# A vision tower on eight cores: token projection streamed by contraction chunk, positions added by a selection matmul, first weight fold moved behind the scores

**Trace summary.** One profiled execution on the slowest core, in us unless ns is written; L12 is line 12 of the kernel. 1 busy time (PEld: TensorE's weight loads), 2 busy tenths in 40 slices (PEclk: granted clock), 3 DMA queues, 4 the chain that ended last, 5 costly groups with the idle time before them and its releaser, 6 DMA issues.

```text
span 123.5 us, 1989 instructions; the slowest of 8 cores (110.9 to 123.5 us)
## 1 busy us (share of the span) xinstructions
PE 98.0 (79%) x568; PEld 71.2 (58%) x568; DVE 53.9 (44%) x154; ACT 49.1 (40%) x98; POOL 47.1 (38%) x74
## 2 busy tenths in 40 slices
PE   2879169999840699980099999999799997999990
PEld 3756046866620588950055474555479796677770
DVE  5015174455099666899869330112129533000002
ACT  0000008688901977799997621010000240622210
POOL 7930441153894999999699000000002200000000
PEclk9999955999998559996555555555555569999999
DMA  3997999979926800945500000000000010000002
GB/s 24 256 231 144 288 325 362 229 128 307 167 61 168 173 0 0 223 122 142 197 3 0 0 0 0 0 0 0 0 5 0 1 1 0 0 0 8 0 0 96
DMA packets 6544, 11.30 MB, mean 92 GB/s; under 512 B 1669, under 2 KB 5030, under 8 KB 6022
## 3 DMA queue, kind: packets, MB, share of 16 engines
q1 hardware_dynamic: 6534, 11.18, 37.0%
HBM read 8.78 MB, written 2.40 MB: 91 GB/s over the span
## 4 chain that ended last, share of the span: by engine, by line
PE 46%; DMA 15%; SPq 9%; issue 9%; DVE 9%; ACT 5%; POOL 4%; DVEq 0%; POOLq 0%; ACTq 0%
DMA f_down_low<-in_down_low 15%; SPq L275 9%; PE bank L417 8%; PE bank L422 8%; PE bank L499 6%; PE bank L506 6%; PE bank L492 6%; PE bank L446 5%; DVE acc L931 3%; PE bank L485 3%; PE bank L332 2%; PE bank L458 2%; ACT v_main L597 2%; POOL n L799 2%; DVE diag_up_high L849 1%
## 5 line engine op out<-in xcount | busy, mean ns | idle before, releaser
L791 POOL TENSOR_SCALAR u<-s,inv_freq,turns 128x288 f32<-128x288 f32 (+1 forms) x20 | 17.9, 904 | 1.5 <-DVE n L916 1.5
L417 PE MATMUL bank<-v_main,acc 128*36 128x68 f32 x64 | 10.7, 323 | 6.7 <-ACT v_main L597 6.7
L341 PE MATMUL bank<-w_tok,xT 128*96 128x256 f32 x36 | 11.0, 469 | 5.4 <-DMA xT<-in_x 5.2
L417 PEld LDWEIGHTS bank<-v_main,acc 128*36 128x36 f32 x64 | 6.7, 166 | 13.2 <-issue 13.2
L757 POOL TENSOR_TENSOR rstd<-var,half_pow 96x3 f32<-96x3 f32 x2 | 1.7, 862 | 28.8 <-DVE var L873 28.8
L931 DVE SCALAR_TENSOR_TENSOR acc<-n,small,acc 128x288 f32<-128x288 f32 (+1 forms) x24 | 11.7, 541 | 0.8 <-ACT n L638 0.6
L341 PEld LDWEIGHTS bank<-w_tok,xT 128*96 128x96 f32 x36 | 6.9, 201 | 8.9 <-issue 6.3
L470 PE MATMUL bank<-w_con,diag_down_high 128*128 128x256 f32 x16 | 6.3, 562 | 5.8 <-ACT s L597 5.8
L422 PE MATMUL bank<-v_rest,acc 32*36 32x136 f32 x32 | 10.6, 433 | 0.0
L638 ACT ACTIVATE n<-n 128x648 f32<-128x648 f32 x10 | 7.5, 747 | 7.7 <-DVE n L916 7.7
L916 DVE SCALAR_TENSOR_TENSOR n<-n,u 128x648 f32<-128x648 f32 x10 | 8.4, 844 | 4.3 <-POOL n L799 4.2
(11 more groups left out here) (110 smaller groups left out, 167.8 us busy)
## 6 DMA issues: line engine op xcount, KB each, us to landing
w_exp<-in_w_exp SPq DMA_DIRECT2D x1, 1028.0 KB, 15.1
up_scratch<-half_up SPq DMA_DIRECT2D x1, 1028.0 KB, 9.9
w_exp<-up_scratch SPq DMA_DIRECT2D x4, 257.0 KB, 4.7
w_attn<-in_w_attn SPq DMA_DIRECT2D x2, 512.0 KB, 17.1
w_con<-in_w_con SPq DMA_DIRECT2D x1, 1024.0 KB, 15.3
down_scratch<-half_down SPq DMA_DIRECT2D x4, 256.0 KB, 4.0
w_con<-down_scratch SPq DMA_DIRECT2D x1, 1024.0 KB, 5.5
xT<-in_x SPq DMA_DIRECT2D x3, 288.0 KB, 6.9
```

The costliest lines, as they stand in the source:

```text
L341: ins = pe.matmul(b[0:TT, 0:E], xT[:, tt, k, :], w_tok[:, k, :], start=(k == 0), stop=(k == KC - 1))
L417: pe.matmul(out, acc[:, hg, par * MAIN + img * TOK:par * MAIN + (img + 1) * TOK], v_main[:, img, 2 * hg + par, :].rearrange("p (h w) -> p ...
L791: pool.tensor_scalar(u[:, c % 2, columns], s[:, hg, columns], inv_freq[:, f:f + 1], turns[:, at:at + 1], ALU.mult, ALU.add).then_inc(u_oth ...
```

**Timings so far.**

| what | us |
| --- | --- |
| median of 3 runs | 116.18 |
| lowest, highest run | 115.28, 116.4 |
| the profiled execution's span (core 2, its slowest) | 123.5 |
| spans of its eight cores | 110.9 to 123.5 |
| TensorE busy in that span | 98.0 (79%) |
| DVE, ACT, POOL busy | 53.9, 49.1, 47.1 |

**Computes.**

```python
h = einsum('bnd,ed->bne', patchify(x), W_proj) + b_proj + pos_emb      # 64 images, 36 tokens, 768 -> 256
a = layernorm(h)
q, k, v = a @ Wq.T + bq, a @ Wk.T + bk, a @ Wv.T + bv                  # 16 heads of 16
sim = q @ k.T / sqrt(16) / (abs(temperature) + 0.1)
scores = sum(alpha[f] * sin(2*pi * sim / freq[f] + phi[f]) for f in range(5))
w = sigmoid(scores); w = w / (sum(w) + 1e-10)
h = h + (layernorm((w @ v) @ Wo.T + bo) * gamma + beta)
# FFN: W_exp (256 -> 1024), a 10-stage butterfly, gelu, a 10-stage butterfly, W_con (1024 -> 256)
h = h + ffn(layernorm(h))
```

**Patch.**

- The image patches and `W_proj` are put side by side in one input `front`, loaded in six chunks of the contraction (128 of 768 rows each). TensorE keeps all three token tiles open and adds each chunk to all three as it lands.
- Position embedding and projection bias become one more matmul with a 37-row selection matrix (`place`), which ScalarE's queue loads beside `small`. The POOL additions to `pos` and the DVE additions to the tokens are gone; the first layer norm reads PSUM, and ACT copies the tokens to `h0` after the normed tile is made.
- The load order changes: front, wq and wk, the four butterfly factors, `w_exp`, `w_con`, wv and wo, rows.
- The first up fold moves from between the transposes to behind the scores. Its ACT drains move between sine terms 1 to 3; the drains of the first down fold, the spreading of v and the drains of the second up fold move one or more terms later.
- DVE grows `up_low` and `down_high` only after all three norms, and places `down_low` after the first fraction instead of before it.

```diff
-    names = [("tok", t) for t in range(NT)] + [("lnT", 0, 0), ("lnT", 0, 1)]
-    names += [("fold", 0, blk) for blk in range(6)] + [("lnT", 0, 2)] + [("fold", 0, blk) for blk in range(6, NB)]
+    names = [("tok", t) for t in range(NT)] + [("lnT", 0, t) for t in range(NT)]
     names += [("k", 0), ("q", 0), ("k", 1), ("q", 1)]
     names += [("s", hg, r) for hg in range(HG) for r in range(5)]
+    names += [("fold", 0, blk) for blk in range(NB)]
     names += [("fold", 1, c) for c in range(4)] + [("v",), ("vr",)]
...
-            load("tok_a", w_tok[:, 0:KC // 2, :], t["w_tok"][:, 0:KC // 2, :])
-            load("x0", xT[:, 0], t["x"][0])
-            load("tok_b", w_tok[:, KC // 2:, :], t["w_tok"][:, KC // 2:, :])
-            load("small", small[:, :], t["small"])
-            load("x1", xT[:, 1], t["x"][1])
-            load("proj", row_proj[:, :], t["rows"][0].partition_broadcast(TT))
-            load("pos", pos[:, :, :], t["pos"])
-            load("up_low", factors["up_low"][:, :], t["up_low"])
-            load("x2", xT[:, 2], t["x"][2])
+            for k in range(KC):
+                load(f"front{k}", front[:, k, :], t["front"][:, k, :])
+            load("wqk", w_attn[:, 0:2], t["w_attn"][:, 0:2])
+            for h in ("up_low", "down_high", "up_high", "down_low"):
+                load(h, factors[h][:, :], t[h])
             load("w_exp", w_exp[:, :, :], t["w_exp"])
-            load("wqk", w_attn[:, 0:2], t["w_attn"][:, 0:2])
-            load("down_high", factors["down_high"][:, :], t["down_high"])
             load("w_con", w_con[:, :, :], t["w_con"])
             load("wvo", w_attn[:, 2:4], t["w_attn"][:, 2:4])
...
-            load("up_high", factors["up_high"][:, :], t["up_high"])
-            load("down_low", factors["down_low"][:, :], t["down_low"])
...
-            def tokens(tt):
-                b = open_turn(pe, "tok", tt)
-                pe.wait_ge(loaded[f"x{tt}"], 16)
-                pe.wait_ge(loaded["tok_a"], 16)
+            def tokens():
+
+                tiles = [open_turn(pe, "tok", tt) for tt in range(NT)]
+                pe.wait_ge(loaded["place"], 16)
+                for tt in range(NT):
+                    pe.matmul(tiles[tt][0:TT, 0:E], place[:, tt * TT:(tt + 1) * TT], place[:, TOKENS:],
+                              start=True, stop=False)
                 for k in range(KC):
-                    if k == KC // 2:
-                        pe.wait_ge(loaded["tok_b"], 16)
-                    ins = pe.matmul(b[0:TT, 0:E], xT[:, tt, k, :], w_tok[:, k, :],
-                                    start=(k == 0), stop=(k == KC - 1))
-                close_turn(ins, "tok", tt)
+                    pe.wait_ge(loaded[f"front{k}"], 16)
+                    for tt in range(NT):
+                        ins = pe.matmul(tiles[tt][0:TT, 0:E], xT[:, k, tt * TT:(tt + 1) * TT], w_tok[:, k, :],
+                                        start=False, stop=(k == KC - 1))
+                        if k == KC - 1:
+                            close_turn(ins, "tok", tt)
...
-            for tt in range(NT):
-                tokens(tt)
-            ln_turn(0, 0)
-            ln_turn(0, 1)
-            pe.wait_ge(loaded["w_exp"], 16)
-            pe.wait_ge(diag_ready["up_low"], DIAG)
-            for blk in range(6):
-                fold_up_low(blk)
-            ln_turn(0, 2)
-            for blk in range(6, NB):
-                fold_up_low(blk)
+            tokens()
+            for tt in range(NT):
+                ln_turn(0, tt)
...
             for hg in range(HG):
                 scores(hg)
+            pe.wait_ge(loaded["w_exp"], 16)
+            pe.wait_ge(diag_ready["up_low"], DIAG)
+            for blk in range(NB):
+                fold_up_low(blk)
             pe.wait_ge(loaded["w_con"], 16)
...
+            act.dma_start(place[:, :], t["place"]).then_inc(loaded["place"], 16)
+            act.dma_start(small[:, :], t["small"]).then_inc(loaded["small"], 16)
...
+            def keep_tokens(tt):
+
+                b = wait_filled(act, "tok", tt)
+                act.wait_ge(xn_ready[0], tt + 1)
+                drain(copy(h0[:, tt, :], b[0:TT, 0:E]), "tok", tt)
...
                 if c == 0:
                     drain_scores(1)
-                if c in (2, 3):
-                    for half in range(2):
-                        drain_down_high(2 * c - 4 + half)
-                if c in (4, 5):
-                    spread_v((c - 4,))
+                    place_matrices("down_high")
+                if c in (1, 2):
+                    for blk in range(3 * c - 3, 3 * c):
+                        drain_up_low(blk)
+                if c == 3:
+                    drain_up_low(6)
+                    drain_up_low(7)
+                    drain_down_high(0)
+                if c == 4:
+                    for half in range(1, 4):
+                        drain_down_high(half)
                 if c == NF:
                     sigmoid(0)
-                if c == 6:
-                    spread_v((2,))
-                if c in (7, 8):
+                if c in (5, 6, 7):
+                    spread_v((c - 5,))
+                if c == 8:
                     for half in range(2):
-                        drain_up(c - 7, half)
+                        drain_up(0, half)
             sigmoid(1)
+            for half in range(2):
+                drain_up(1, half)
...
-            pool.wait_ge(loaded["pos"], 16)
-            pool.wait_ge(loaded["proj"], 16)
-            for tt in range(NT):
-                add_row(pos[:, tt, :], pos[:, tt, :], row_proj[:, :], pos_ready)
...
-            for tt in range(NT):
-                token_tile(tt)
-                token_stats(tt)
-                if tt == 0:
-                    grow("up_low", 0)
-                    grow("up_low", 1)
...
-            for r in range(HALF):
-                grow("down_high", r)
+            def token_moments(tt):
+                token_stats(tt)
+                mean(0, tt)
+                variance(0, tt)
+
+            token_moments(0)
+            token_moments(1)
+            normed(0, 0)
+            token_moments(2)
+            normed(0, 1)
+            normed(0, 2)
+            for h in ("up_low", "down_high"):
+                for r in range(HALF):
+                    grow(h, r)
             drain_k(0)
             drain_k(1)
             place_matrices("up_high")
+            fraction(0)
             place_matrices("down_low")
-            fraction(0)
```

More of the change, by code:

```diff
@@ L107, in build @@
         col = {name: small[:, where] for name, where in SMALL.items()}
-        pos = sb("pos", TT, NT, E)
-        row_proj, row_gamma, row_beta = (sb(f"row_{n}", TT, E) for n in ("proj", "gamma", "beta"))
+        place = sb("place", TOK + 1, TOKENS + E)
+        row_gamma, row_beta = (sb(f"row_{n}", TT, E) for n in ("gamma", "beta"))
         row_bv = sb("row_bv", P, E)
@@ L112, in build @@
         ones_row = sb("ones_row", 1, TT)
-        xT = sb("xT", P, NT, KC, TT)
-        w_tok = sb("w_tok", P, KC, E)
+        front = sb("front", P, KC, TOKENS + E)
+        xT, w_tok = front[:, :, 0:TOKENS], front[:, :, TOKENS:]
         w_attn = sb("w_attn", P, 4, EC, E)
@@ L175, in build @@
         loaded = {name: sem(f"{name}_loaded") for name in (
-            "small", "pos", "proj", "gamma", "beta", "bv", "bo", "x0", "x1", "x2", "tok_a", "tok_b", "wqk", "wvo",
+            "small", "place", "gamma", "beta", "bv", "bo", *(f"front{k}" for k in range(KC)), "wqk", "wvo",
             *HALVES, "w_exp", "w_con", "up_back", "down_back", "hid")}
@@ L184, in build @@
         consts = sem("consts")
-        pos_ready = sem("pos_ready")
         hb_ready = sem("hb_ready")
@@ L275, in load @@
                 sp.dma_start(dst, src).then_inc(loaded[name], 16)
-            load("tok_a", w_tok[:, 0:KC // 2, :], t["w_tok"][:, 0:KC // 2, :])
-            load("x0", xT[:, 0], t["x"][0])
-            load("tok_b", w_tok[:, KC // 2:, :], t["w_tok"][:, KC // 2:, :])
-            load("small", small[:, :], t["small"])
-            load("x1", xT[:, 1], t["x"][1])
-            load("proj", row_proj[:, :], t["rows"][0].partition_broadcast(TT))
-            load("pos", pos[:, :, :], t["pos"])
-            load("up_low", factors["up_low"][:, :], t["up_low"])
-            load("x2", xT[:, 2], t["x"][2])
+            for k in range(KC):
[3 more added lines that the diff above has]
+                load(h, factors[h][:, :], t[h])
             load("w_exp", w_exp[:, :, :], t["w_exp"])
-            load("wqk", w_attn[:, 0:2], t["w_attn"][:, 0:2])
-            load("down_high", factors["down_high"][:, :], t["down_high"])
             load("w_con", w_con[:, :, :], t["w_con"])
             load("wvo", w_attn[:, 2:4], t["w_attn"][:, 2:4])
-            load("bv", row_bv[:, :], t["rows"][3].partition_broadcast(P))
-            load("up_high", factors["up_high"][:, :], t["up_high"])
-            load("down_low", factors["down_low"][:, :], t["down_low"])
```

(46 more changed lines are left out.)

**Estimate beforehand.** The prediction took the sine chain's start and the start of TensorE's nearly gapless stretch at 61.64 us as bounds, with the moved fold's DRAM trip as new limit. 116.2 - 3.5 (earlier values) - 2 (clock) = 110.7 us, range 105.5 to 117.

**Outcome.** Slower: a run takes 9.0% more time than it did.

The changed kernel takes 126.6 us (median of 4 runs, 126.05 to 127.08) where the kernel before takes 116.29 us beside it. The ratio is 1.0903, with a 95% interval of 1.0812 to 1.0993: about 10 us slower.

A forecast was written before the change was run, and what follows sets the result against it.

The forecast's parts named there:

- the new limit: Ahead of values: the moved up fold's store and read back put the matrix back at 51 to 52 us.
- the first fraction at 29.5 us: Opening of the sine chain: with POOL's factors loaded early, the first fraction comes 9 us sooner than 38.78 us.
- the three norms done at 17.5 us: Token front: last chunk lands at 13 us, norms end at 17.5 us, then k and q end at 24 us.
- the store of 5 us: Half-folded matrix to DRAM: the store takes some 5 us, against 9.9 us before among loads.
- the offset between chain and trip: From sine chain to DRAM trip: first fraction at about 29.5 us, the moved fold's last drain at about 40 us.
- values at 58 us: Start of values on TensorE, after second fold and bias rows of 5 to 8 us: 3.5 us sooner than before.
- The slower ending: Store keeps 9.9 us, folds run at half clock: values at 66 us, time about 120.5 us; slower by over 1%: 0.12.
- 2 us back through the clock: Directly before values: folds replace a 6.70 us idle stretch after which core 2 got half clock; 2 us gained.
- the 2.5 us that DVE was to wait for v: Sine chain: v waits for banks ACT drains only in term 3, DVE waits for v; 2.5 us lost.
- The 56.5 us: Start of values on TensorE that the spread v alone would allow.

**Why the prediction was wrong.**

It forecast 110.7 us, 5.5 us faster; the kernel takes 126.6 us, 10 us slower.

**The main cause is where the first up fold went.** Its result is stored to DRAM and read back, and the second up fold stands ahead of the values on TensorE. Behind the scores the fold is drained by ACT between sine terms 1 to 3, so its store is issued at 49.8 us instead of 26.9 us; store and read take 17 us, TensorE waits 13.3 us for them, and values, the products of the attention weights with v that open TensorE's last and nearly gapless stretch, start at 74.9 instead of 61.6 us on the slowest cores. The prediction named this trip as the new limit, which was right, and had values start behind it at 58 us, which was 16.9 us too early; the steps below say where. With only this move made in the kernel before, the time rose by 7.7% (6.6 to 8.8); the whole change gave 9.0%. With the fold put back ahead of the k projection in the changed kernel, 3.7% were left. With the store and the read taken out and nothing else, 4.2% were left. The halves do not add up, since a late front costs less where values wait for the trip.

**Step that failed first: the first fraction at 29.5 us.** The first fraction opens the sine chain, and it came at 39.1 us. The prediction had the last chunk land at 13 us and the three norms done at 17.5 us; it never asked when the selection matrix lands, and put TensorE's own time for the tokens at nothing. The landing was right within a microsecond (on the slowest core the slowest chunk landed 10.2 us behind its issue, and the last issue was at 3.4 us, so all were there by 13.6 us). `place` is the first addend, and TensorE waited for it until 9.8 us; then its 6 products and the 36 of the chunks, as the rows count them, ran one behind the other, 13.4 us in all, to 23.2 us. With this addend put last, TensorE began at 6.1 to 6.4 us, the tokens ended at about 18 us, the first fraction came at about 34 us, and the time was 4.9% above before (3.8 to 5.9) instead of 9.0%. The other 4.5 us of the miss are TensorE's products for the tokens: even then the last four chunks and the positions took it from 11.0 to 17.8 us without a wait, and the norms were done at 21.9 us, 4.4 us behind the forecast; they followed the tokens' end by 4 us, much as the prediction had them follow the last landing. Behind the norms the errors cancelled: k and q took 5.8 to 7.1 us and not about 4.12 us (in the changed kernel, whose k and q took 5.6 to 7.1 us, the granted clock from 27 to 30 us was 0.50 on six cores and 0.70 and 0.72 on the others), and the rest of the way to the fraction was a little shorter than forecast. What the early factor loads saved, the late tokens took: the factor load was no longer waited for, and the fraction was as late as before.

**Step two: the store of 5 us.** The prediction named 9.9 us as the duration before, put the excess down to the loads that ran beside it and gave no row for the 5 us. With no load beside it the store still took 9.7 us on the slowest core and 6.6 to 9.2 us on the others (9.5 to 12.0 us over the cores before), so the loads were a microsecond or two. Most of it is the shape: eight pieces of 1028 bytes per partition. With the same bytes written as one piece of 8224 bytes per partition it took 4.0 us, the wait of TensorE fell from 13.3 to 7.4 us and the kernel took 122.2 us, 4.4% above before. The Trainium skill, "DMA: Bandwidth & Descriptors", section "How a descriptor splits into AXI transactions", says that a descriptor which does not start on a multiple of 256 B fetches bytes that it does not use; rows of 1028 bytes mostly start so, and its section "Why small descriptors are slow (HBM only)" adds a fixed cost for each packet. The direction agrees with these runs (9.7 us in short pieces, 4.0 us in long ones); whether either of the two accounts for the difference, and how much of it, no run here shows.

**Step three: the offset between chain and trip was right, and so carried the errors on.** The last drain of the moved fold, and with it the store, was forecast 10.5 us behind the first fraction, and 39.13 to 49.77 us, 10.6 us, was measured. The read was put at 6.4 us and took 7.4 us (59.55 to 66.99 us), the fold and bias rows at 5 to 8 us and took 7.9 us. So values at 58 us became 74.9 us: 9.6 us from the chain's start, 4.8 us from the store, 1 us from the read, the rest from the fold. The slower ending that the prediction named, a store of 9.9 us with values at 66 us, had the right mechanism but kept the early chain.

**Step four: 2 us back through the clock.** The prediction counted 2 us because the second fold would stand directly ahead of values where the kernel before is idle. On six of eight cores more came back: from the start of values to the last sum the changed kernel took 44 us, where before took 49 to 50 us on five cores, and the clock rows show 1.00 instead of 0.50 in the first 12 us of it. But on two cores (1 and 4) the clock fell to 0.50 again and the stretch took 48.5 us, and the slowest core is what is timed. It was also not won as the prediction said, by having no idle stretch ahead: 28 idle products put into that stretch of the kernel before left its time unchanged (ratio 0.9964, 0.9909 to 1.0019) and its clock at 0.50 in the values. What decides the clock there is open. So on the core that is timed about 1 us came back: 48.5 us where before took 49 to 50 us. The clock also hides part of the trip's cost on the other cores: without the trip values start some 7 us sooner, but at half clock, and the time falls by only 5.6 us.

**What did not happen:** the 2.5 us that DVE was to wait for v. DVE drained v directly behind its fourth accumulation, at 52.06 us, and the sine terms kept their pace. But ACT's copies that spread v now stand a term later, and that has a price of its own, which the trip hides: with the store and the read taken out values waited for the last of these copies and started 26.3 us behind the first fraction, where the kernel before has 22.9 us. That is 3.5 us, of the size of the term but not by its mechanism. The 56.5 us that the prediction gives for the spread v do not follow from its own terms either (29.5 + 22.9 + 2.5 is 54.9 us); the sum does not use them.

**What to carry to other kernels.**

Before a producer is moved later, follow its result to its last reader with every wait on the way. Here a fold of 4 us had a 17 us trip through DRAM behind it, which the early place hid and the late place exposed. When an accumulation is streamed, the addend that lands last belongs at the end of the order: look at each operand's landing, the smallest ones too. And before a transfer's duration is put down to what runs beside it, look at the length of its pieces: here the same 1 MB took 9.7 us or 4.0 us by that alone.

**What the runs showed of the hardware that I had not expected.**

- A store of 1 MB to DRAM took 9.7 us (6.6 to 9.7 over the cores) in pieces of 1028 bytes and 4.0 us (3.9 to 4.1) in pieces of 8224 bytes, with hardly any other traffic of the core in either. The 6.6 us are of the one core that stored 2 us ahead of the others; whether eight stores at once lengthen the short pieces, no run here separates.
- TensorE's wait for `place`, the selection matrix of 78.6 KB, issued at 1.06 us on ScalarE's queue, ended only at 9.8 us, beside six loads of 272 KB that took 8.4 us (median) on SyncE's queue. A small load issued first on its own queue was not early.
- The same products ran at full clock on six cores and at half clock on two cores of one execution, and 6.4 us of busy products ahead of them, at clock 1.00, did not keep it: in that run values started at 62.5 us and the clock was 0.50 from about 64 to about 74 us. The Trainium skill, "TensorE: Matmul & The Clock Gate", section "Part 1: The HAM clock gate", says that activity releases the throttle; the rise to 1.00 during values themselves (0.98 in 72 to 78 us of the kernel before) agrees with it. The fall behind the busy products does not follow from how busy the rows show TensorE to be: 5.57 of 6 us in 60 to 66 us, and 6.00 of 6 us in 66 to 72 us at clock 0.50.
